# Routing tiles in groups of two, with the second halves of both norms a slot later

**Trace summary.** How to read it: one execution, slowest core, us unless ns; L and a number is a source line. 1 busy time by engine, 2 the same in 40 slices (tenths; PEclk the granted TensorE clock), 3 DMA queues, 4 the chain that set the end, 5 groups by cost and what they waited for, 6 DMA issues and landing times.

```text
span 634.5 us, 15571 instructions
## 1 busy us (share of the span) xinstructions
PE 514.4 (81%) x3806; PEld 480.1 (76%) x3806; DVE 506.4 (80%) x2139; ACT 331.2 (52%) x808; POOL 329.9 (52%) x375
## 2 busy tenths in 40 slices
PE   1786981878888787410999999999999999999992
PEld 0675871667676676300999999999999999999992
DVE  5497783777989878950799899999989999998993
ACT  2767661566767564100555555555555555555550
POOL 3002180454575747768356565656555655555554
PEclk9989876878979798555899999999999999999998
DMA  8742119643431101168777777777777778777730
GB/s 225 200 109 85 49 49 259 174 134 97 127 101 57 53 32 52 57 152 267 198 224 213 205 224 217 230 231 207 241 234 221 223 224 236 213 219 212 217 89 0
DMA packets 92711, 103.99 MB, mean 164 GB/s; under 512 B 14035, under 2 KB 63469, under 8 KB 92624
## 3 DMA queue, kind: packets, MB, share of 16 engines
q1 hardware_dynamic: 80208, 82.37, 45.7%
q0 software_dynamic: 10688, 19.33, 9.2%
q10 hardware_dynamic: 1728, 1.29, 0.9%
HBM read 79.90 MB, written 26.56 MB: 168 GB/s over the span
## 4 chain that ended last, share of the span: by engine, by line
DVE 45%; PE 18%; issue 15%; ACT 7%; POOL 5%; DVEq 4%; DMA 3%; POOLq 1%; ACTq 0%; SPq 0%
DVE xn L1068 8%; DVE with_low L1076 7%; DVE plus_low L1096 7%; DVE with_both L1081 7%; PE ps_h L1141 6%; DVE xt_lo L1060 4%; ACT xn L553 4%; POOL scratch L521 4%; PE ps_agg L1156 3%; DVE pre L739 2%; PE ps_gate L1165 2%; PE ps_t L1131 2%; PE ps_t L1148 2%; DVE result L1101 2%; DVEq L1081 2%
## 5 line engine op out<-in xcount | busy, mean ns | idle before, releaser
L536 POOL DMA_INDIRECT out<-result,out_at x182 | 183.2, 1007 | 141.7 <-DVE result L1101 111.6
L1237 PE MATMUL ps_y<-w_all,gel 128*128 x1456 | 177.0, 275 | 0.0
L1237 PEld LDWEIGHTS ps_y<-w_all,gel 128*128 128x128 f32 x1456 | 170.2, 192 | 0.0
L646 ACT ACTIVATE gel<-ps_hid,w_s 128x256 f32<-128x256 f32 x364 | 142.8, 474 | 32.8 <-PE ps_hid L1228 32.8
L521 POOL DMA_INDIRECT scratch<-pay_early,rows_at x80 | 81.0, 1013 | 131.6 <-DVE pay_early L913 66.7
L1226 PE MATMUL ps_hid<-xt_hi,w_s 128*128 128x256 f32 x364 | 110.9, 305 | 0.0
L639 ACT ACTIVATE xt_hi<-ps_xt 128x256 fp32r<-128x256 f32 x91 | 34.9, 384 | 138.8 <-PE ps_xt L1214 135.2
L1227 PE MATMUL ps_hid<-xt_lo,w_s 128*128 128x256 f32 x364 | 103.1, 283 | 0.0
L1228 PE MATMUL ps_hid<-xt_hi,w_s 128*128 128x256 f32 x364 | 103.0, 283 | 0.0
L1081 DVE SCALAR_TENSOR_TENSOR with_both<-b_rows,pay_c,with_low 128x128 f32<-128x128 f32 x182 | 56.0, 349 | 25.9 <-DVE with_low L1076 25.9
L1141 PE MATMUL ps_h<-w_c,xt 128*128 128x256 f32 x256 | 70.6, 426 | 0.0
(11 more groups left out here) (168 smaller groups left out, 751.4 us busy)
## 6 DMA issues: line engine op xcount, KB each, us to landing
w_s<-w_dram SPq DMA_DIRECT2D x182, 257.0 KB
pay_c<-scratch SPq DMA_DIRECT2D x91, 133.0 KB, 2.2
xs<-in_x SPq DMA_DIRECT2D x32, 256.0 KB, 3.7
adjs<-in_adj SPq DMA_DIRECT2D x32, 256.0 KB, 4.2
out<-result,out_at POOLq DMA_INDIRECT x182
scratch<-zeros POOLq DMA_DIRECT2D x16, 133.0 KB, 4.9
w_dram<-w_block SPq DMA_DIRECT2D x1, 2056.0 KB, 9.2
scratch<-pay_early,rows_at POOLq DMA_INDIRECT x80
```

The costliest lines, as they stand in the source:

```text
L536: pool.indirect_dma_start(out_rows, bass.IndirectOffsetOnAxis(out_at[:, t % OUT_RING, s:s + 1], 0), result[:, t % OUT_RING, s], None, boun ...
L646: last = nc.scalar.activation(gel[:, t % 2, HC * i + c], ps_hid[:, t % 2, i, c], ACT.Gelu, bias=bias[:, c:c + 1])
L1237: last = nc.tensor.matmul(ps_y[t % 2][:, s, i], gel[:, t % 2, HC * i + c, s * P:s * P + P], w2_all[:, c, bass.ds(e * P, P)], start=c == 0, ...
```

**Starting point.**

| what | before |
|---|---|
| time, median of 3 runs | 635.21 us (634.42 to 636.31) |
| the profiled execution: its time, its span | 636.12 us, 634.5 us |
| VectorE (DVE), TensorE matmuls (PE) busy over the span | 506.4 us (80%), 514.4 us (81%) |
| VectorE busy from 100 to 140 us, from 180 to 220 us | 28.05 us, 34.59 us |
| one slot in the middle of the first stage | 6.8 us (the same piece of the chain, twelve tiles apart, at 137.33 and 218.91 us) |
| the last routing step of the last tile ends | 273.0 us |
| the last scatter to `scratch` in the chain starts | 284.85 us |
| first work of the second stage on VectorE (`xn`) | 299.50 us |

**Task.**

```python
h = LN(x)
msg = einsum('bij,biu->bju', adj, h @ W_msg) / max(deg, 1)      # deg = sum of adj over i
x = x + relu(h @ W_upd + msg + gnn_bias)
xf = LN(x)
p = softmax(xf @ gate_w + gate_b)
top2_vals, top2_idx = top_k(p, 2)
out = x + sum over the two experts e of p_e * (gelu(xf @ W1[e] + b1[e]) @ W2[e] + b2[e])
```

**Modification.**

`ROUTE_GROUPS` becomes two groups of one tile and fifteen of two; a group of two is routed in the two slots behind it, 18 steps in the first and 9 in the second. The second halves of both norms (steps 6 and up) move from the end of a slot into the next one. Statistics of x run 9 slots ahead and the ring of x holds 12 tiles; tile 0 is normalised and its transpose kept right after the first guess. W1 is loaded before the rings are filled, its halves are split at tiles 2 and 3, and its store is issued by GpSimd instead of SyncE; the load of W2 moves to another tile.

```diff
@@ -38,14 +38,13 @@
 
 
 NORM_GROUPS = [1, 3] + 7 * [4]
-ROUTE_GROUPS = [1, 3] + 6 * [4] + [2, 1, 1]
+ROUTE_GROUPS = [1, 1] + 15 * [2]
 SIZES = sorted(set(ROUTE_GROUPS))
 MOST = 4 * G
-STATS_AHEAD = 7
+STATS_AHEAD = 9
 CAST_AHEAD = 3
-W1_SPLIT = 4
 NORM_AHEAD = 3
-X_RING = 10
+X_RING = 12
 ADJ_RING = 10
 EARLY = 80
 
@@ -53,6 +52,8 @@
 LN2 = 9
 DEG = 3
 ROUTE = 27
+
+SHARES = {1: [27], 2: [18, 27], 3: [9, 18, 27], 4: [9, 18, 27, 27]}
 
 
 SP_FILLS = 4
@@ -111,7 +112,7 @@
         n, i = ROUTE_GROUPS[own], k - ROUTE_FIRST[own]
     else:
         n, i = 1, 0
-    return j, 1 + ROUTE * i // n, 1 + ROUTE * (i + 1) // n
+    return j, 1 + (SHARES[n][i - 1] if i else 0), 1 + SHARES[n][i]
 
 
 def gnn_moe(nc, x, adj, w_msg, w_upd, gnn_bias, gate_w, gate_b, w1, b1, w2, b2, out, scratch, w1_dram):
@@ -385,26 +386,25 @@
                 load_x(k)
                 load_adj(k - 3)
             sp.dma_start(gate_b_rows[:], gate_b.partition_broadcast(P)).then_inc(gate_b_in, 16)
-            for k in range(7, ADJ_RING):
+            sp.dma_start(w1_raw[:], w1.rearrange("e d h -> d e h")).then_inc(w1_in, 16)
+            with nc.allow_non_contiguous_dma(reason="8 KB of biases, once"):
+                for c in range(HC):
+                    sp.dma_start(w1_block[:, :, 2 * H + c].bitcast(F32), b1[:, c * P:c * P + P].rearrange("e h -> h e"))\
+                      .then_inc(w1_in, 16)
+            for k in range(X_RING - 3, ADJ_RING):
                 load_adj(k)
             for k in range(X_RING, TILES):
                 load_x(k)
-                load_adj(k)
-
-                if k == X_RING:
-                    sp.dma_start(w1_raw[:], w1.rearrange("e d h -> d e h")).then_inc(w1_in, 16)
-                    with nc.allow_non_contiguous_dma(reason="8 KB of biases, once"):
-                        for c in range(HC):
-                            sp.dma_start(w1_block[:, :, 2 * H + c].bitcast(F32), b1[:, c * P:c * P + P].rearrange("e h -> h e"))\
-                              .then_inc(w1_in, 16)
-                if k == X_RING + W1_SPLIT + 2:
-                    sp.wait_ge(w1_lo_ready, 1)
-                    sp.dma_start(w1_dram.rearrange("e h c -> h e c"), w1_block[:].bitcast(F32)).then_inc(w1_stored, 16)
-                if k == X_RING + W1_SPLIT + 6:
+                load_adj(k - X_RING + ADJ_RING)
+
+                if k == X_RING + 4:
                     for c in range(HC):
                         sp.dma_start(w2_all[:, c].rearrange("h (e d) -> h e d", d=P),
                                      w2[:, c * P:c * P + P].rearrange("e h d -> h e d")).then_inc(w2_in, 16)
                     sp.dma_start(b2_rows[:], b2.rearrange("e d -> (e d)").partition_broadcast(P)).then_inc(w2_in, 16)
+
+            for k in range(TILES - X_RING + ADJ_RING, TILES):
+                load_adj(k)
 
 
             sp.wait_ge(fill_ready, 1)
@@ -502,18 +502,21 @@
 
             for j, n in enumerate(ROUTE_GROUPS):
                 for k in range(ROUTE_FIRST[j], ROUTE_FIRST[j] + n):
+                    if k == 2:
+
+                        pool.wait_ge(w1_hi_ready, 1)
+                        pool.wait_ge(w1_in, 3 * 16)
+                        nc.gpsimd.tensor_tensor(w1_block[:, :, H:2 * H], w1_raw[:], w1_block[:, :, 0:H].bitcast(F32),
+                                                ALU.subtract).then_inc(w1_lo_ready, 1)
+                        pool.wait_ge(w1_lo_ready, 1)
+                        pool.dma_start(w1_dram.rearrange("e h c -> h e c"), w1_block[:].bitcast(F32))\
+                            .then_inc(w1_stored, 16)
                     if k == EARLY // G - 4:
                         pool.wait_ge(w1_stored, 16)
                         nc.gpsimd.iota(pay_late[:, :, TOKEN].bitcast(I32), [[P, GRAPHS - EARLY]], base=EARLY * P,
                                        channel_multiplier=1).then_inc(late_tokens, 1)
                     if k == 0:
                         pool.wait_ge(consts_ready, 2)
-                    if k == 4:
-
-                        pool.wait_ge(w1_hi_ready, 1)
-                        pool.wait_ge(w1_in, 3 * 16)
-                        nc.gpsimd.tensor_tensor(w1_block[:, :, H:2 * H], w1_raw[:], w1_block[:, :, 0:H].bitcast(F32),
-                                                ALU.subtract).then_inc(w1_lo_ready, 1)
                     if k == EARLY // G:
                         pool.wait_ge(late_tokens, 1)
                     pool.wait_ge(route_step, ROUTE * (j + 1))
@@ -539,9 +542,9 @@
 
         @block.scalar
         def _(act):
+            act.dma_start(w_all[:, 2 * P:], gate_w).then_inc(w_in, 16)
             act.dma_start(w_all[:, 0:P], w_upd).then_inc(w_in, 16)
             act.dma_start(w_all[:, P:2 * P], w_msg).then_inc(w_in, 16)
-            act.dma_start(w_all[:, 2 * P:], gate_w).then_inc(w_in, 16)
             act.dma_start(bias_rows[:], gnn_bias.partition_broadcast(P)).then_inc(bias_in, 16)
             nc.scalar.preload_act_table_set("natural_log_exp_and_others")
 
@@ -600,7 +603,7 @@
                 nc.scalar.activation(power2[:, 0:n], top2[:, 0:n], ACT.Exp).then_inc(powers_ready, 1)
 
             for k in range(-STATS_AHEAD, TILES + 1):
-                if inside(k + 2):
+                if inside(k + 2) and k + 2 > 0:
                     keep_xt1(k + 2)
                 if inside(k + 1):
                     keep_h(k + 1, 0)
@@ -612,15 +615,19 @@
                     take_powers(share[0])
                 if share and share[1] <= 9 < share[2]:
                     take_second_power(share[0])
-                if inside(k + NORM_AHEAD):
+                if inside(k + NORM_AHEAD) and k + NORM_AHEAD > 0:
                     normalise(k + NORM_AHEAD)
                 if inside(k + CAST_AHEAD):
                     cast_adj(k + CAST_AHEAD)
                 if ends(NORM_GROUPS, k + STATS_AHEAD) is not None:
                     first_guess(ends(NORM_GROUPS, k + STATS_AHEAD))
+                if k == -STATS_AHEAD:
+
+                    normalise(0)
+                    keep_xt1(0)
                 if ends(ROUTE_GROUPS, k) is not None:
                     second_guess(ends(ROUTE_GROUPS, k))
-                if k == W1_SPLIT:
+                if k == 3:
                     act.wait_ge(w1_in, 3 * 16)
                     nc.scalar.activation(w1_block[:, :, 0:H], w1_raw[:], ACT.Copy).then_inc(w1_hi_ready, 1)
 
@@ -926,31 +933,42 @@
                             route(routed, step)
                             step += 1
 
+
+                norm_dev, second_dev = ends(NORM_GROUPS, ahead - 1), ends(ROUTE_GROUPS, k - 1)
+
                 degrees(k, 1)
-                routes(1)
+                second_norm(second_dev, 6)
                 degrees(k, 2)
-                routes(1)
+                second_norm(second_dev, 7)
                 degrees(k, 3)
+                second_norm(second_dev, 8)
                 row_statistics(ahead, 0)
                 if inside(k):
                     mean_messages(k)
+                second_norm(second_dev, 9)
                 row_statistics(ahead, 1)
                 if inside(k):
                     graph_output(k)
+                first_norm(norm_dev, 6)
                 row_statistics(ahead, 2)
+                first_norm(norm_dev, 7)
                 routes(1)
+                first_norm(norm_dev, 8)
                 row_statistics(ahead, 3)
+                first_norm(norm_dev, 9)
+                routes(1)
+                first_norm(norm_dev, 10)
+                output_statistics(k, 0)
                 routes(1)
                 first_norm(norm, 1)
                 first_norm(norm, 2)
                 first_norm(norm, 3)
-                first_norm(norm, 4)
-                output_statistics(k, 0)
-                first_norm(norm, 5)
                 output_statistics(k, 1)
                 routes(1)
+                first_norm(norm, 4)
                 output_statistics(k, 2)
                 routes(1)
+                first_norm(norm, 5)
                 output_statistics(k, 3)
                 routes(1)
                 second_norm(second, 1)
@@ -959,23 +977,7 @@
                 second_norm(second, 4)
                 routes(1)
                 second_norm(second, 5)
-                first_norm(norm, 6)
-                routes(1)
-                first_norm(norm, 7)
-                routes(1)
-                first_norm(norm, 8)
-                routes(1)
-                first_norm(norm, 9)
-                routes(1)
-                first_norm(norm, 10)
-                second_norm(second, 6)
-                routes(1)
-                second_norm(second, 7)
-                routes(1)
-                second_norm(second, 8)
-                routes(1)
-                second_norm(second, 9)
-                if k == -STATS_AHEAD:
+                if k == 1 - STATS_AHEAD:
                     centre_weights()
                 routes(ROUTE)
 
```

**Forecast.** VectorE was taken as nearest its limit in the first stage, the only one affected. Gains of 11 us (W1), 4 us (end) and some 7 us (start-up, slow slots), less 12 us: about 10 us faster, 625 us, range 613 to 635 us.

**Outcome.** Slower: a run takes 0.78% more time than it did.

The kernel after the change takes 640.13 us (639.31 to 641.23) against 635.21 us before: 1.0078 times the time of before, with an interval of 1.0058 to 1.0098. The profiled execution after has a span of 638.5 us. The second stage is untouched: from the first `xn` to the end of the span it takes 335.0 us before (634.5 less 299.5) and 334.6 us after (638.5 less 303.9). The loss in the two profiled executions, 4.0 us of span, is made before that point, which comes 4.4 us later.

A forecast was written before the change was run, and what follows sets the result against it.

The forecast's parts named there:

- a slot later the guess is there: First stage: halves of both norms, waiting 11.5 and 9.6 us for ScalarE's guess, wait no more; up to 20 us.
- The price of a pair of slots: First stage, VectorE: two tiles with one routing, x statistics and norms take about 14.4 us, 7.2 us a tile against 6.8.
- The adverse case: First slot's 18 steps run as one dependent chain: 15.5 us per two tiles, about 641 us; slower by over 0.3%: 0.17.
- The 12 us for the smaller groups: First stage, VectorE: fixed cost paid twice as often, 12 us over 32 tiles after the norm waits are used up.
- The W1 term: First stage: x tiles no longer held up behind the splitting and storing of W1; 10 to 13 us gained.
- The end of the stage: First stage's end: groups of two leave no scatter queue on GpSimd, long single-tile slots go; about 4 us gained.
- start-up and uneven slots: First stage: some 7 us gained in the start-up and slow slots.

**Why the prediction was wrong.**

The forecast was 625 us, some 10 us faster; measured were 640.13 us, 0.8% slower.

**The main cause.** Routing tiles in groups of two costs 24 us: with groups of four put back and everything else of the change kept, the kernel took 615.96 us, against 640.13 us. Two things grew, and one shrank. VectorE's fixed cost grew: 222 more small instructions, 22.9 us more busy time (529.7 against 506.8 us). A wait grew: the second halves of the second norm wait for ScalarE's first guess of the reciprocal square root 14 times, for 19.8 us, against 10.1 us with groups of four. And VectorE waited 7.3 us less for what TensorE aggregates. ScalarE had the guess queued behind 2.2 us of normalising and casting for later tiles. Moving its two short instructions ahead of that work, with every step of the groups of two kept, brought the kernel to 616.23 us. The rest of the change gained 19.3 us (635.21 to 615.96 us), and the groups of two used up more than that.

**The step that failed: "a slot later the guess is there".** The forecast took the waits of both norms, up to 20 us, for gone. For the first norm 12.5 us of waits did go to nothing. For the second norm the wait grew from 11.3 to 19.8 us. A later slot moves the reader, but it was not looked up when the writer runs: with the variance ready at 149.93 us ScalarE began the guess at 152.61 us, since it keeps its program's order. And with twice as many groups the wait comes twice as often. Nor is a wait that goes always time won: with groups of four put back, the first norm's waits (5.1 us over the twelve tiles from the 15th on) were gone too, but these tiles took 81.4 us against 81.6 us before, since VectorE then waited 6.3 instead of 2.1 us for what TensorE aggregates.

**The price of a pair of slots was right for slots without waits.** Forecast were 14.4 us for two tiles with one routing, 7.2 us a tile. With the guess moved, pairs took 14.37 and 13.97 us; in the kernel after the change a pair took 16.44 us, of which 1.63 us were the wait for the guess and 0.73 us one for the aggregate. Over the twelve tiles from the 15th on, a tile took 6.8 us before, 7.9 us after and 6.9 us with the guess moved. The 0.7 us above the forecast come to some 22 us over 32 tiles, an estimate; that is more than the 15 us by which the forecast was missed, and with the wait gone the kernel took 616.23 us, 9 us less than forecast. The adverse case that was named, 15.5 us a pair from the bare chain of 18 steps and 641 us in all, came near the result by luck: the chain alone makes pairs of 14 us, and its own terms (30 us more, 22 us of gains) add up to 643 us.

**The 12 us for the smaller groups were a net price.** They were counted over 32 tiles after the norm waits had been used up, so the bare price in the forecast is up to 32 us. Measured are 22.9 us more of busy time; it was the wait that stayed, not the steps, that made the net price too small. Where the guess was early, groups of two instead of four still cost 11.6 us (616.23 against 604.62 us): 21.3 us of busy time, less 7.0 us of waits and 3.2 us won behind the routing, come to 11.1 us. An addition of the gate's bias shows where the fixed cost comes from: it takes 292 ns on 128x128 elements and 226 ns on 128x64, so halving a group saves less than a quarter of such a step and doubles the number of steps. The page "VectorE: DVE Perf Modes" of the Trainium skill, in its section on the TRN2 errata, says that operations that read SBUF pay a fixed extra cost per instruction, so that many small tiles pay it each time; the two durations agree.

**The W1 term was right in kind.** 10 to 13 us were counted for x tiles no longer held behind the store of W1; VectorE's waits for x fell from 12.8 to 4.3 us, by 8.5 us. No run changed W1 alone.

**The end of the stage gave more than was counted, by the slots and not by the scatters.** 4 us were counted, for scatters that no longer queue and for the long single-tile slots that go. From the start of the 27th tile's slot to the end of the routing it took 56.9 us before, 47.8 us after, and 53.0 us with groups of four put back. Behind the routing nothing was won against the kernel before: to the first work of the second stage it took 26.1 us before (273.4 to 299.5 us), 27.1 us after (276.8 to 303.9 us) and 28.9 us with groups of four put back. The reading was wrong there: the last scatter before the change was taken to start at 284.85 us and starts at 293.66 us; after the change it starts at 294.65 us, behind a pause of GpSimd of 6.18 us. So it comes 17.9 us after the routing instead of 20.3 us, but from it to the first work of the second stage it is 9.2 us instead of 5.8 us; why the rows land later stays open.

**Start-up won little by itself.** Some 7 us had been counted for start-up and uneven slots. VectorE's first wait for what TensorE aggregates fell from 7.33 to 2.96 us, but the first tile's slot started only 1.0 us sooner (22.39 against 23.43 us). No run was made for this term alone.

**What to carry to other kernels.**

When a value is fetched later to hide another engine's answer, look up in the trace when that engine starts on it, and what stands ahead of it in its own queue: moving the reader is worth nothing if the writer has longer work first. Here two instructions of 0.2 us each, moved ahead of 2.2 us of work for later tiles, were worth 24 us, and 11 us with groups of four. Halving a batch of small VectorE steps doubles their fixed cost (22.9 us here), so it pays only where that engine would otherwise wait; and of several long waits on other engines (39.5 us on TensorE here) only a run shows which lies on the path.

**What was not expected of the hardware.**

A GpSimd operation with two inputs held a VectorE operation until it had ended itself. In the kernel before, a maximum of two tiles of 16 columns took 4575 ns in place of some 150 to 170 ns, while GpSimd subtracted the halves of W1 (4.18 us from 91.88 us). After the change the same happened to another routing step, and in each of the five experiments one VectorE operation took 3.95 to 4.82 us beside that subtraction. GpSimd's subtraction and the VectorE step after the change, from two timelines of the same kernel:

```profile
56.51 4.18 POOL L509 TENSOR_TENSOR w_block<-w_raw,w_block 128x2048 fp32r<-128x2048 f32 x1
```

```profile
56.29 4.50 DVE L831 TENSOR_TENSOR below<-logits,top 128x64 f32<-128x64 f32 x1
```

It happens once in every kernel here, so it explains no difference. The Trainium skill's "GPSIMD Engine Reference" (Specifications) says that GpSimd shares its SBUF interfaces with VectorE, with contention for VectorE instructions that have two SBUF inputs; these rows agree.

GpSimd's last scatters are interrupted in every kernel here by a pause that no other engine's work releases: 3.15 us before the change, 6.18 us after it, 8.04 us with groups of four put back. In the 6.18 us after the change the DMA engines were full with the fills of `scratch` and the first weights (mean 248 GB/s), and in the 3.15 us before it they were nearly idle (24 GB/s). What the pause is stays open; no run here was made for it.
